# Sending each edge's mean along with its sort record

## The diff under test

The mean of an edge is now formed inside the "d" passes, in the row where the key's run ends (`share` is one over the count there and 0 elsewhere). In `sort_edges` a scan that runs backwards spreads that row over all edges of the run, and POOL scatters 68 words for each edge into `moved_rows`: 64 of the mean, the row's number and the three words of before. `moved_pass` reads `moved_rows` in order and scans it. It takes the place of the gathers of conv0s and of `unpack_sorted`. Both node phases after "d" passes are gone; the gathers of conv1s read `sums` directly, by the row number that came with the sort (`sedge`). The masks of src get a phase of their own. conv1s does two units of `Distances` a chunk (`per=2`), since conv0s no longer does any.

```diff
 def sort_edges(first_row, key, second, third, fill=False):
+                def load_rows(i, b):
+                    if not zero(i):
+                        sp.wait_ge(moved[b], i * 16 * T)
+                    sp.dma_start(recs[b][:, :, 0:F], cols(sums[0:EP, :], chunk(i * 2 + b))).then_inc(rows_in[b], 16)
...
                 def scatter(i, b):
                     pool.wait_ge(packed, i * 2 + b + 1)
+                    if fill:
+                        pool.wait_ge(filled, i * 2 + b + 1)
...
+                def fill_part(i, b, g):
+                    ch = i * 2 + b
+                    if g == GF:
+                        dve.wait_ge(rows_in[b], i * 16 + 16)
+                        dve.wait_ge(kept, ch + 1)
+                        c0 = chunk(ch) * T
+                        dve.tensor_copy(nxp[:, :], nx[:, bass.ds(c0, T)]).then_inc(fprep, 1)
+                        dve.tensor_copy(ec[:, :], epos[:, bass.ds(c0, T)]).then_inc(fprep, 1)
+                        dve.wait_ge(fprep, ch * 2 + 5)
+                    if g >= GF:
+                        n = NGP - GF
+                        for f in range((F + 1) * (g - GF) // n, (F + 1) * (g - GF + 1) // n):
+                            v = ec[:, ::-1] if f == F else recs[b][:, ::-1, f]
+                            dve.tensor_tensor_scan(recs[b][:, ::-1, f], nxp[:, ::-1], v, after[:, f:f + 1],
+                                                   ALU.mult, ALU.add).then_inc(tail, 1)
+                    if g == NGP - 1:
+                        dve.wait_ge(tail, (ch + 1) * (F + 1))
+                        dve.tensor_copy(after[:, :], recs[b][:, 0, 0:F + 1]).then_inc(kept, 1)
+                        dve.sem_inc(filled, 1)
...
 def sum_pass(name, o, idx_arr, table, to, last, first, per, mean=False, hist=None, beside=()):
+                    if mean:
+                        dve.tensor_copy(share_p, share[:, bass.ds(ch * T, T)]).then_inc(shared, 1)
+                        w = share_p.unsqueeze(2).to_broadcast([P, T, F])
+                        dve.tensor_tensor(rows[b][:, :, :], rows[b][:, :, :], w, ALU.mult).then_inc(meant, 1)
...
+    def moved_pass(last):
+                def load(i, b):
+                    if not isinstance(i, int) or i:
+                        sp.wait_ge(taken[b], i * 16)
+                        sp.wait_ge(stored[b], i * 16)
+                    sp.dma_start(rows[b][:, :, :], cols(moved_rows, i * 2 + b)).then_inc(rows_in[b], 16)
+                def store(i, b):
+                    sp.wait_ge(carried, i * 2 + b + 2)
+                    sp.dma_start(cols(sums_s[0:EP, :], i * 2 + b), rows[b][:, :, 0:F]).then_inc(stored[b], 16)
...
-                sum_pass(name, o, keys, tab, last, quarter, hist if first_pass else None,
-                         beside=[masks_of[o]] if conv == 0 else [])
-                        node_phase(name + "n", mean_of_edges, fetch=("d", sums, F), stores=[(tab, a_g)])
-                    unpack_sorted(skey, sdst, sbase)
+        sum_pass("conv0d", "d", src_in, tab, sums, last, 0, 1, mean=True, hist=hist, beside=[masks_d])
+        sort_edges(first_row, src_in, dst_in[1:EP + 1], base_in, fill=True)
+        moved_pass(last)
+        masks_alone("s", skey)
+        sum_pass("conv1d", "d", src_in, tab, sums, last, 1, 1, mean=True)
+        sum_pass("conv1s", "s", sedge, sums, sums_s, last, 2, 2)
```

More of the change, by code:

```diff
@@ L996, in sum_pass @@
     @phase
-    def sum_pass(name, o, idx_arr, table, last, quarter, hist=None, beside=()):
+    def sum_pass(name, o, idx_arr, table, to, last, first, per, mean=False, hist=None, beside=()):
         S = lambda n: [sem(f"{name}_{n}{b}") for b in range(2)]
@@ L1314, in carry @@
     @phase
-    def carry(name, o, src, last, lastmax):
+    def carry(name, o, src, last, lastmax, mean=False):
+        FC = F + 1 if mean else F
         W_ = 2 * F if lastmax is not None else F
@@ new lines, in gnn_resnorm @@
+    masks_d = lambda c, block, pt: masks("d", dst_in, c, block, pt)
+    convs = ExitStack()
+    share = alloc(convs, "share", [P, NT])
+    with ExitStack() as c:
+        last = alloc(c, "last", [P, F + 1])
+        hist = {k: alloc(c, f"hist_{k}", [P, P]) for k in "ds"}
+        first_row = alloc(c, "first_row", [P, P])
+        sum_pass("conv0d", "d", src_in, tab, sums, last, 0, 1, mean=True, hist=hist, beside=[masks_d])
+        pointers(hist, first_row, "s")
+        carry("conv0d", "d", sums, last, None, mean=True)
+        sort_edges(first_row, src_in, dst_in[1:EP + 1], base_in, fill=True)
@@ new lines, in gnn_resnorm, with hidden @@
+    with ExitStack() as c:
+        last = alloc(c, "last", [P, F])
+        moved_pass(last)
+        masks_alone("s", skey)
+        carry("conv0s", "s", sums_s, last, None)
+        A, A2 = alloc(c, "A", [P, NJ, F]), alloc(c, "A2", [P, NJ, F])
+        def hidden(dve, link, g, rows, small, vec, extra):
+            link(dve.tensor_tensor(rows[:, :, :], rows[:, :, :], pc(inv["s"][:, g * G:(g + 1) * G]), ALU.mult))
+            link(dve.tensor_tensor(rows[:, :, :], rows[:, :, :], bc(vec[0]), ALU.add))
+            link(dve.tensor_scalar(A[:, g * G:(g + 1) * G, :], rows[:, :, :], 0.0, None, ALU.max))
+        node_phase("conv0n", hidden, fetch=("s", sums_s, F), weights=[(bd["a2"], A2)],
+                   source=lambda g, rows: A[:, g * G:(g + 1) * G, :], vectors=[W["L0_gnn_b1"]], stores=[(tab, group(A2))])
@@ new lines, in gnn_resnorm, with convolved @@
+    with ExitStack() as c:
+        last = alloc(c, "last", [P, F + 1])
+        sum_pass("conv1d", "d", src_in, tab, sums, last, 1, 1, mean=True)
+        carry("conv1d", "d", sums, last, None, mean=True)
+        sum_pass("conv1s", "s", sedge, sums, sums_s, last, 2, 2)
+        carry("conv1s", "s", sums_s, last, None)
+        A = alloc(c, "A", [P, NJ, F])
+        def convolved(dve, link, g, rows, small, vec, extra):
+            link(dve.tensor_tensor(rows[:, :, :], rows[:, :, :], pc(inv["s"][:, g * G:(g + 1) * G]), ALU.mult))
+            link(dve.tensor_tensor(rows[:, :, :], rows[:, :, :], bc(vec[0]), ALU.add))
+            link(dve.tensor_tensor(xg(g, 0), xg(g, 0), rows[:, :, :], ALU.add))
+        node_phase("conv1n", convolved, fetch=("s", sums_s, F), norm=True, weights=[(bd["fc"], A)], source=xg,
+                   vectors=[W["L0_gnn_b2"]], stores=[(tab, group(A))])
```

317 lines of the change are left out of this document (222 added, 95 removed).

## What the kernel has to compute

```python
def _hypergraph_conv(x, node_idx, edge_idx, D_inv, B_inv, W, b):
    xt = x @ W
    e = B_inv[:, None] * segment_sum(xt[node_idx], edge_idx)
    out = D_inv[:, None] * segment_sum(e[edge_idx], node_idx)
    return out + b
```

## Baseline

| what | us |
|---|---|
| median of 3 runs (19115.64 to 19124.38) | 19123.9 |
| the profiled execution | 19094.94 |
| its span, first to last instruction | 19093.2 |
| conv0d, first gather to last store | 2111.2 |
| scatters of the sort, first to last | 2225.7 |
| conv0s, first gather to the carry phase | 2109.0 |

### One profiled run, no edit

The page is one execution under the profiler, slowest core; times in us unless marked ns, Lnnn a source line. Parts: engine busy times, 40 slices in busy tenths (PEclk is TensorE's granted clock), DMA queues, the critical chain, the costliest instruction groups (busy, mean ns, idle before and its releaser), DMA issues. The chain is left out here.

```text
span 19093.2 us, 115245 instructions
## 1 busy us (share of the span) xinstructions
PE 3925.2 (21%) x22754; PEld 2997.9 (16%) x22754; DVE 11032.8 (58%) x31616; ACT 2936.0 (15%) x3836; POOL 13993.7 (73%) x14151
## 2 busy tenths in 40 slices
PE   2333276663111111111111112222110000100000
PEld 2222166563000010000000012122110000100000
DVE  5777576563333323333233338999855555599998
ACT  1111122221111111111111112222200000011111
POOL 5777677777777767777777767777677777677775
PEclk6555588886555555555555555555555555555555
DMA  2222111010222212222222223333322222244442
GB/s 91 60 60 60 53 40 31 26 31 27 60 60 60 60 53 60 60 60 58 55 59 59 59 54 107 124 118 116 110 62 75 80 78 77 80 143 139 140 140 101
DMA packets 595585, 1425.00 MB, mean 75 GB/s; under 512 B 323512, under 2 KB 324045, under 8 KB 546866
## 3 DMA queue, kind: packets, MB, share of 16 engines
q1 hardware_dynamic: 141422, 929.39, 12.6%
q0 software_dynamic: 452336, 477.62, 12.1%
q10 hardware_dynamic: 1348, 12.78, 0.2%
HBM read 670.38 MB, written 754.41 MB: 75 GB/s over the span
## 5 line engine op out<-in xcount | busy, mean ns | idle before, releaser
L791 POOL DMA_INDIRECT rows<-tab,idx x11648 | 11457.4, 984 | 3728.8 <-issue 3558.4
L1081 DVE TENSOR_TENSOR_SCAN rows<-held,last,rows 128x64 f32<-128x64 f32 (+1 forms) x6656 | 1620.2, 329 | 3936.8 <-DMA rows<-tab,idx 3936.8
L483 POOL DMA_INDIRECT rec<-recs,sidx x1664 | 1718.7, 1033 | 547.4 <-issue 506.9
L860 PE MATMUL dist_ps<-dist_w,a3T 65*128 65x512 f32 x416 | 392.8, 1100 | 4851.0 <-issue 2544.9
L1278 DVE TENSOR_TENSOR_SCAN H<-logits,H,neg_d 128x52 f32<-128x52 f32 x4096 | 903.5, 304 | 62.5 <-issue 27.2
L1308 DVE TENSOR_TENSOR_SCAN DN<-XB,last,VB 128x52 f32<-128x52 f32 x4096 | 909.7, 304 | 0.0
L1308 DVE TENSOR_TENSOR_SCAN DN<-XB,last,PB 128x52 f32<-128x52 f32 x4096 | 907.4, 305 | 2.3
L860 PEld LDWEIGHTS dist_ps<-dist_w,a3T 65*128 65x128 f32 x416 | 122.2, 324 | 4993.1 <-issue 4734.8
L920 DVE TENSOR_REDUCE held<-SQ 128x16 f32<-128x1024 f32 x208 | 254.7, 1224 | 765.7 <-ACT SQ L891 765.7
L1235 ACT ACTIVATE PB<-XB 128x3328 f32<-128x3328 f32 x64 | 190.5, 2977 | 3206.8 <-DVE XB L1285 3206.8
L905 ACT ACTIVATE held<-held 128x16 f32<-128x16 f32 x104 | 17.5, 168 | 4152.4 <-DVEq L922 4152.4
(11 more groups left out here) (361 smaller groups left out, 15336.7 us busy)
## 6 DMA issues: line engine op xcount, KB each, us to landing
sums<-rows SPq DMA_DIRECT2D x104, 2048.0 KB, 6.8
sums<-DN SPq DMA_DIRECT2D x64, 3328.0 KB
rows<-tab,idx POOLq DMA_INDIRECT x11648
maxes<-H SPq DMA_DIRECT2D x64, 1664.0 KB
spread<-zeros SPq DMA_DIRECT2D x26, 2080.0 KB
own<-spread SPq DMA_DIRECT2D x26, 2080.0 KB, 7.4
dists<-Y SPq DMA_DIRECT2D x104, 512.0 KB
side<-in_attr SPq DMA_DIRECT2D x32, 1664.0 KB
```

The source lines that it names most:

```text
L483: pool.indirect_dma_start(rec, bass.IndirectOffsetOnAxis(ap=idx[b][:, j:j + 1], axis=0), recs[b][:, j, :], None).then_inc(moved[b], 16)
L791: pool.indirect_dma_start(rows[b][:, j, :], None, table, bass.IndirectOffsetOnAxis(ap=idx[b][:, j:j + 1], axis=0)).then_inc(rows_in[b], 16)
L860: t = pe.matmul(self.p1[:, 8 * h:8 * h + 8, :].rearrange("p a f -> p (a f)"), self.a3T[:, :], dist_w[:, h * 512:(h + 1) * 512], start=True ...
L1081: dve.tensor_tensor_scan(rows[b][:, :, f], k, rows[b][:, :, f], last[:, f:f + 1], ALU.mult, ALU.add).then_inc(scanned, 1)
```

## On the chip

New time over old: 0.9045, so faster.

The changed kernel takes 17293.24 us (median of 4 runs, 17287.15 to 17302.69), against 19120.65 before: a ratio of 0.9045, 95% interval 0.9029 to 0.9061. The profiled execution takes 17287.82, its span is 17286.1.

What follows compares the result with a forecast made beforehand. POOL's issuing of indirect DMAs was taken as the bound in the gather and scatter passes. Terms −269 + 66 − 1587 + 12 + 34 = −1744 gave 17351 us profiled, 17380 as a median, range 17270 to 17650.

Steps and rivals of the forecast that it cites:

- A: Two node phases after the "d" passes go, with their indirect DMAs: 269 us gained.
- The start of the sort: First scatter waits until the whole first chunk is ranked and filled, plus two dependent DMAs: 66 us lost, once.
- B: Sort: 65 backward scans a chunk at 0.243 us; DVE needs 80.9 of 85.6 us, POOL still sets the pace.
- the rival price of 0.486: Sort: a backward scan costs 0.486 us, DVE becomes the bound, about 17675 us in all; chance 0.14.
- C: `moved_pass` replaces the unpacking and conv0s's gathers: 551 us instead of 2138.3, 1587 gained; strided store taken at 13 us.
- The lower bound for the store: Moved pass: strided store of 8192 pieces at 16.3 ns over 16 engines plus 1.6, at least 10.0 us.
- the pass's 477 and 589: Moved pass: its time in us if the strided store takes 10.0 or 18.9 instead of the chosen 13 (515).
- R2: conv1s: the second unit of `Distances` becomes the bound, 5.5 us a chunk, 138 in all, 17518 us; chance 0.10.
- D: "d" passes: multiplication for the means hidden by DVE's waits except in the last chunk: 12 us lost.
- E: conv1s: two units of `Distances` take 72 us a chunk, below 79.9; only the last chunk shows, 34 us lost.
- R3: conv1s: gathers from `sums` cost 0.1 us more than from `tab`, 166 us in all, 17546 us; chance 0.06.
- R4: Sort and moved pass: strided DMAs go piece by piece, 134 us each, about 20260 us, slower than before; chance 0.04.

## Afterwards

### Why the prediction was right

**A held to a microsecond or two**: both node phases were gone. **The start of the sort came out by luck.** Its 66 us were 61 for DVE's longer first chunk and 5 for two dependent DMAs, a term that no row showed. Before, DVE's first work on the keys:

```profile
2393.94 0.20 DVE L540 TENSOR_SCALAR di<-raw 128x64 int32<-128x64 int32 x1 [1.81 <-DMA raw<-base]
```

And after, the cast that now stands ahead of that work:

```profile
2284.67 0.15 DVE L663 CAST after<-elast 128x1 f32<-128x1 int32 x1 [12.62 <-DMA after<-sums,elast]
```

The first is 6.9 us behind POOL's first instruction of the sort (2387.02), the second 20.3 (2264.33): DVE stands still for 12.6 us until the second DMA has landed, so this term is 13.4 and not 5. From there to the first scatter are 38.2 us before and 90.8 after, 52.6 more and not 61. The two errors of 8 cancel.

**B's reasoning held, its price for POOL didn't.** A backward scan is issued every 0.242 us (median of the trace), the value that I took, and the rival price of 0.486 is out. The 329 ns behind that rival price are no sign of dearer shapes: they are the duration of one scan of 128x64, and the backward ones, too, take 328 while the next begins after 0.242:

```profile
L650 DVE TENSOR_TENSOR_SCAN recs<-nxp,after,recs 128x64 f32<-128x64 f32 x1346 | 347.0, 328 | 0.8
```

DVE's need was put at 80.9 and is 75.4. Shorter waits for PE are some 1.2 us of these 5.5 (149.6 us in 2600 to 4500 before, 118.6 in 2600 to 4400 after); the rest was not taken apart. The load of rows is not quite hidden from DVE, 16.7 us in 16 waits up to 4400, but POOL doesn't feel it. What failed is the sentence that POOL "still sets the steady pace" at the 85.6 us of before. POOL does set the pace, but that pace was no constant of POOL: of 85.6, 64 × (1.033 − 0.968) = 4.2 were collisions with DVE's one-hots, and after the change it is 64 × (1.005 − 0.968) = 2.4. The difference over 26 chunks is 47, the measured 45.6. That collisions are the cause is shown by the kernels without them, before and after, which both stand at 968 ns. That DVE's order decides how many there are is shown by the counts of scatters over 1.05 us: 336 before, 295 without scans, 245 in the changed kernel, 324 with the scans at the front. So the 45.6 us were a gain that no term of the prediction foresaw. Why this order of the change meets fewer than before was not taken apart further.

**C was right in form, its one chosen number too high.** With the store at 11.0 instead of 13 the formula gives (17 + 11.0 + 7.4)/2 = 17.7 a chunk, measured 17.8; that is 22 of the 32 us, and the rest lies in the end of the pass, some 20 us where 23 and a barrier of 4 were put. The masks alone were 21 as forecast. The lower bound for the store was read too low: 154 packets of 256 B would be 0.039 MB, and the earlier trace rows has 0.03. By the packet records 28 of them are of 4 B, and the 126 of 256 B took 18.0 ns each; that makes the bound 8192 × 18.0/16 + 1.6 = 10.8, next to the 11.0 measured. Two slips besides: the pass's 477 and 589 leave the last store at 13 (474 and 595 with the bounds' own), and R2's 5.5 a chunk is 85 − 79.9 = 5.1.

**D is 8 over its 12**, of which conv0d is 7: its gathers stand 1.257 us apart instead of 1.253. Eight of the kernels above, with the same code in these passes, show 2110.6 to 2110.8 for conv1d and 2140.4 to 2141.0 for conv0d, 13 to 14 in all above before; so some 6 us of the 8 differ from run to run. The multiplication itself is hidden in conv1d, where the gathers keep their distance of 1.248 us in those kernels.

**E and R2**: conv1s's gathers keep their 945 ns and 1.25 us, and one unit shows at the end, 36.6 (33 in seven of the kernels above, against the forecast's 34). DVE still waits for rows there, 263.2 us in 25 waits:

```profile
DVE rows L1190 <- DMA rows<-sums,idx: 263.2, 25, 68.4
```

Without the first, 68.4, that is 8.1 a chunk, and the forecast's 79.9 − 72 was 7.9. **R3** is out: a gather from `sums` takes 945 ns, as one from `tab` does in conv1d; the 984 of the earlier trace rows is a mean over passes that differ (943 in conv1d of the kernel before, 1081 in layer 2). **R4** is out: strided stores land in 11.0 us.

### What to carry to other kernels

Where POOL issues indirect DMAs and bounds a stretch, its pace can have a part that belongs to DVE: look at the spread of one instruction's durations, not only at its mean, before calling a pace fixed. An edit off the critical path can then move the time either way by changing rhythm alone, and a real gain, as the earlier start here, can vanish in it; putting one input of DVE's operations in PSUM took that lottery out, and gains added up again. A wait that has gone uncovers the next one: after the early start it was ScalarE's copies, which the rows of POOL's waits name.

### What the runs showed of the hardware

A scatter that begins while DVE runs an operation of two SBUF inputs waits for its end and takes up to 1.49 us instead of 0.97; with one input in PSUM none of 1664 does. The Trainium skill, "SBUF — State Buffer", section "Who interferes with whom", says that a DVE instruction with at most one SBUF input, outside its 2-port performance modes, does not contend with GpSimd; the kernels with iota in PSUM agree (0 of 1664 scatters over 1.05 us).

Gathers are held up in the same way, in layers that this change doesn't touch. In the changed kernel's similarity pass of layer 3, 25 gathers begin beside the product of two SBUF tiles (L1939) and take 4.08 us in the mean; the other 1639 take at most 0.97. One of them, which ends 0.82 us after the product:

```profile
13014.23 4.42 DVE L1939 TENSOR_TENSOR tmp<-own,rows 128x4096 f32<-128x4096 f32 x1 [35.27 <-DMA rows<-tab,idx]
13015.37 4.10 POOL L883 DMA_INDIRECT rows<-tab,idx  x1 [0.30 <-issue]
```

In layer 2, 315 of 1664 gathers take over 1.05 us, all of them beside a TENSOR_TENSOR of DVE. What this costs in those layers was not tried.

A piece of 256 B costs a DMA engine 17.6 ns in a store from rows of 272 B in SBUF to contiguous rows of DRAM, where contiguous 16 KB rows cost 10.2 ns for as many bytes.
